# One front sequence for projections and counts, other edge batches per stage, and normalisation inside the SAGE stage

## The diff under test

Projections and counting become one phase without a barrier between them. TensorE, VectorE and ScalarE go through the six units of the down projection, the ten tiles of projected rows and then the ten tiles of counts. VectorE makes the first four one-hot rows of a tile ahead of the edge steps of the tile before. GpSimd starts its gathers when all projected rows are stored. The edge batches stepped by VectorE become 12, 52 and 20, and GpSimd's part of a phase now ends five batches earlier than before, so that it gathers no batch which a later phase steps. In the second layer the normalisation goes into the SAGE stage: each tile is normalised, turned and multiplied by the first slab of `w_neigh` in one pipeline.

```diff
-COUNT_BATCHES = 24
-SLAB_BATCHES = 6
-MIX_END = COUNT_BATCHES + SLAB_BATCHES * (D // (2 * HD))
+COUNT_BATCHES = 12
+EDGE_AFTER = (("q", 0), ("kv", 1), ("kv", 4), ("kv", 7), ("q", 1), ("q", 2))
+MIX_SLABS = D // (2 * HD)
+MIX_END = COUNT_BATCHES + len(EDGE_AFTER) * MIX_SLABS + MIX_SLABS // 2
...
+FRONT = [("u", u) for u in range(KH * len(CHUNKS))] + [("x", t) for t in range(T)] + [("c", t) for t in range(T)]
+
+def front_phase(nc, act_hi, act_lo, rms, weights, xl, xr, loops, fill, ident, at, deg_inv, heavy, counts, edges):
...
+            @block.sync
+            def _(sp):
+                fill.issue(sp, 10)
+                for t in range(T):
+                    sp.wait_ge(s_xo, t + 1)
+                    for j, x in enumerate((xl, xr)):
+                        move_rows(sp, x[t * R:(t + 1) * R, :], out[:, t % 2, j, :], s_row_st[t % 2])
+                fill.issue(sp, len(fill.left))
...
             @block.gpsimd
             def _(pool):
-                edges.gpsimd(pool, 0, COUNT_BATCHES)
+                for h in range(2):
+                    pool.wait_ge(s_row_st[h], LANDED * T)
+                edges.gpsimd(pool, 0, COUNT_BATCHES - AHEAD)

             @block.vector
             def _(dve):
+                def sources(lo, base, i):
+                    for j in range(TURN):
+                        q = (lo + i) * (TURN // 2) + j // 2
+                        dve.wait_ge(s_used, TURN * (base + i) + j + 1)
+                        dve.tensor_scalar(hot_s[:, j, :], node[:, :], ends[:, 0, j % 2, bass.ds(q, 1)], None,
+                                          ALU.is_equal).then_inc(s_hot, 1)
...
+                for kind, j in FRONT:
...
+                    else:
+                        lo, num, base = now
+                        with dve.Fori(1, num) as i:
+                            sources(lo, base, i)
+                        if j + 1 < T:
+                            now = spans(dve, j + 1)
+                            sources(now[0], now[2], 0)
+                        while todo.u < COUNT_BATCHES * max(0, j - 3) // (T - 4):
+                            todo.step()
-                for t in range(T):
-                    lo, num, base = spans(dve, t)
-                    with dve.Fori(0, num) as i:
-                        for j in range(TURN):
...
-                    while todo.u < COUNT_BATCHES * (t + 1) // T:
-                        todo.step()
...
 # mix_phase
-                    edges.gpsimd(pool, COUNT_BATCHES, MIX_END)
+                    edges.gpsimd(pool, COUNT_BATCHES - AHEAD, MIX_END - AHEAD)
...
                     if todo is not None and i < len(flat) and flat[i][1:] in EDGE_AFTER:
+                        todo.step()
+                    if todo is not None and i < len(flat) and flat[i][0] % 2 and flat[i][1] == "pair":
                         todo.step()
...
 # output_phase
-                    edges.gpsimd(pool, MIX_END, BATCHES)
+                    edges.gpsimd(pool, MIX_END - AHEAD, BATCHES)
...
-                        if todo is not None and i in ((5, 9), (1, 4, 6, 9), (1, 4, 6, 9), (2, 5, 8))[g] and todo.left():
+                        if todo is not None and i in ((2, 5, 9), (1, 4, 6, 9), (1, 4, 6, 9), (1, 4, 6, 9))[g] and todo.left():
...
 # sage_phase, VectorE (ScalarE and TensorE have the same order)
+                if new is not None:
+                    for t in range(T + 2):
+                        if t < T:
+                            new.first_half(dve, t)
+                            new.vector(dve, t)
+                        if t == 0:
+                            split(0)
+                        if 1 <= t <= T:
+                            new.remainder(dve, t - 1)
+                        if t >= 2:
+                            z_rest(t - 2)
+                    split(1)
+                else:
+                    split(0)
...
 # gps_kernel
-                            gat_project_phase(nc, *act, rms, weights, xl, xr, loops, fill)
-                        count_phase(nc, ident, at, deg_inv, heavy, counts, edges)
+                            front_phase(nc, *act, rms, weights, xl, xr, loops, fill, ident, at, deg_inv, heavy,
+                                        counts, edges)
...
-            norm_phase(nc, "norm2", xs[0], *act, ident, load=slabs[0].load)
-            sage_phase(nc, "sage0", *act, at, deg_inv, heavy, slabs[0], b0, None, hidden)
+            sage_phase(nc, "sage0", *act, at, deg_inv, heavy, slabs[0], b0, None, hidden, ident, fresh=xs[0])
```

More of the change, by code:

```diff
@@ L132, in norm_phase @@
         pt = [ph.ps(f"pt{h}", [P, 2, BANK]) for h in range(2)]
+        if counts is not None:
+            counts.pm = ph.ps("pm", [P, 2, BANK])
         s_x = ph.sems("x_in", 2)
@@ L475, in __init__ @@
         self.idx = ph.sb("idx", [P, 3, ET], I32)
+        with ExitStack() as room:
+            self.early = room.enter_context(ph.nc.sbuf_tensor("early_wd", [P, KD, HID], F32))
+            self.early_hi, self.early_lo = (room.enter_context(ph.nc.sbuf_tensor(f"early_wd_{s}", [P, KD, HID], F32R))
+                                            for s in ("hi", "lo"))
         self.gl = ph.sb("gl", [P, RING, EB, ROW], F32)
@@ L530, in diagonal @@
     def diagonal(self, pool):
-        pool.wait_ge(self.fill.s_fill, self.fill.count)
         flat = self.scores.rearrange("s h -> (s h)")
@@ L713, in count_phase @@
     TURN = HOTS_DEEP
-    with Phase(nc, "count") as ph:
-        hot_s = ph.sb("hot_s", [R, TURN, N], BF16)
-        hot_d = ph.sb("hot_d", [R, TURN, R], BF16)
-        off = ph.sb("off", [R, TURN, R], F32)
-        a_sb = ph.sb("a_sb", [R, 2, N], F32)
-        a_tr = ph.sb("a_tr", [R, T, R], F32)
-        deg = ph.sb("deg", [R, T, NC], F32)
-        over = ph.sb("over", [R, 1], F32)
-        s_over, s_heavy = ph.sem("over"), ph.sem("heavy")
-        pa = ph.ps("pa", [R, 3, BANK])
-        pt = ph.ps("pt", [R, 3, BANK])
+    with Phase(nc, "proj") as ph:
+        wd, gain, wlr, attb = weights.wd, weights.gain, weights.wlr, weights.attb
+        s_w, s_wlr, s_att = weights.s_w, weights.s_wlr, weights.s_att
+        wd_hi, wd_lo = edges.early_hi, edges.early_lo
+        wlr_hi, wlr_lo = (ph.sb(f"wlr_{s}", [P, KH, 2 * HID], F32R) for s in ("hi", "lo"))
+        d_hi, d_lo = (ph.sb(f"down_{s}", [P, KH, N], F32R) for s in ("hi", "lo"))
+        out = ph.sb("out", [R, 2, 2, ROW], F32)
+        self_ = ph.sb("self", [R, ROW], F32)
+        slope = wd[:, 0:4, :].rearrange("p (k j) n -> p k (j n)", k=KH)
+        lin = ph.sb("lin", [P, KH, 2 * HEADS], F32)
+        lin_hi, lin_lo = (ph.sb(f"lin_{s}", [P, KH, 2 * HEADS], F32R) for s in ("hi", "lo"))
+        hot_s = ph.sb("count_hot_s", [R, TURN, N], BF16)
+        hot_d = ph.sb("count_hot_d", [R, TURN, R], BF16)
+        off = ph.sb("count_off", [R, TURN, R], F32)
+        a_sb = ph.sb("count_a_sb", [R, 2, N], F32)
+        a_tr = ph.sb("count_a_tr", [R, T, R], F32)
+        deg = ph.sb("count_deg", [R, T, NC], F32)
+        over = ph.sb("count_over", [R, 1], F32)
+        bank = [ph.ps(f"bank{b}", [P, BANK]) for b in range(2)]
+        pa = ph.ps("count_pa", [R, 3, BANK])
+        pt = ph.ps("count_pt", [R, 3, BANK])
+        plin = [pt[:, i, 4 * R:4 * R + 2 * HEADS] for i in range(2)]
+        s_lin, s_lhi, s_llo, s_gain = ph.sem("lin"), ph.sem("lhi"), ph.sem("llo"), ph.sem("scaled")
+        s_whi, s_wlo, s_self = ph.sem("whi"), ph.sem("wlo"), ph.sem("self")
+        s_mm, s_hi, s_lo = ph.sem("mm"), ph.sem("hi"), ph.sem("lo")
+        s_xm, s_xo, s_row_st = ph.sem("xm"), ph.sem("xo"), ph.sems("row_st", 2)
@@ new lines, in _ @@
+                sources(now[0], now[2], 0)
+                dve.wait_ge(s_whi, 1)
+                dve.tensor_tensor(wd_lo[:, :, :], wd[:, :, :], wd_hi[:, :, :].bitcast(F32), ALU.subtract) \
+                   .then_inc(s_wlo, 1)
+                dve.wait_ge(s_whi, 2)
+                dve.tensor_tensor(wlr_lo[:, :, :], wlr[:, :, :], wlr_hi[:, :, :].bitcast(F32), ALU.subtract) \
+                   .then_inc(s_wlo, 1)
+                dve.wait_ge(s_att, 16)
+                dve.wait_ge(s_wlo, 1)
@@ L782, in targets, with turned @@
                            .then_inc(s_row, 1)
+                def turned(t):
+                    act.wait_ge(s_at, t + 1)
+                    if t:
+                        act.wait_ge(s_st, LANDED * t)
+                    for b in range(3):
+                        n = min(4, T - 4 * b)
+                        ins = act.activation(a_tr[:, 4 * b:4 * b + n, :],
+                                             pt[:, b, 0:n * R].rearrange("p (b r) -> p b r", r=R), ACT.Copy)
+                    ins.then_inc(s_sb, 1)
                 act.sem_inc(s_row, 2)
+                act.wait_ge(s_gain, KD)
+                act.activation(wd_hi[:, :, :], wd[:, :, :], ACT.Copy).then_inc(s_whi, 1)
+                act.wait_ge(s_wlr, 32)
+                act.activation(wlr_hi[:, :, :], wlr[:, :, :], ACT.Copy).then_inc(s_whi, 1)
                 act.wait_ge(counts.s_span, 1)
@@ L789, in _ @@
```

(136 more changed lines are left out.)

237 lines of the change are left out of this document (69 added, 168 removed).

## The computation

```python
xn = _layernorm(x)
x = x + GAT(xn, edge_index) + linear_attention(xn)   # L0_gnn, L0_mix
x = x + expert_choice_ffn(_layernorm(x))             # L0_ffn
xn = _layernorm(x)
x = x + SAGE(xn, src, dst) + linear_attention(xn)    # L1_gnn, L1_mix
x = x + moe_ffn(_layernorm(x))                       # L1_ffn

# GAT: xl = rms(xn) @ W_down @ Wl, xr = ... @ Wr; for each edge
#   e = sum(leaky_relu(xl[src] + xr[dst]) * att); softmax of e over the edges of dst; sum of alpha * xl[src]; @ W_up
# SAGE layer: h @ W_self + (segment_sum(h[src], dst) / deg) @ W_neigh + b
```

## The kernel as it stood

| What | us |
|---|---|
| profiled execution / its span | 3381.06 / 3379.4 |
| first to last matmul of the projections | 69.71 to 128.18 |
| counting: its first matmul to its last VectorE instruction | 136.94 to 418.81 |
| mix phase: first matmul | 441.55 |
| output phase: first GpSimd instruction, last VectorE instruction | 1031.86, 1171.52 |
| GpSimd busy, of the span | 772.1 (23%) |
| one edge batch on VectorE | 0.69 + 0.69 + 0.69 + 0.17 |

### Its profile

One profiled execution on the slowest core, in us unless ns is written; L12 is line 12 of the kernel. 1 busy time (PEld: TensorE's weight loads), 2 busy tenths in 40 slices (PEclk: granted clock), 3 DMA queues, 4 the chain that ended last, 5 costly groups with the idle time before them and its releaser, 6 DMA issues. The chain is left out here.

```text
span 3379.4 us, 51908 instructions
## 1 busy us (share of the span) xinstructions
PE 2746.8 (81%) x19156; PEld 2556.3 (76%) x19156; DVE 1633.7 (48%) x3162; ACT 964.2 (29%) x1925; POOL 772.1 (23%) x779
## 2 busy tenths in 40 slices
PE   4676677688887869648996799989999799998468
PEld 3544477688877868537885799989999789998267
DVE  6275545455555279555554422235544432226445
ACT  3254422222222055413442201023433211011033
POOL 0255556445454212202221000000000001001154
PEclk7787888788888979767998899999999899999579
DMA  9652233222226398525774411111110564124073
GB/s 223 169 135 65 69 104 85 68 75 79 71 69 190 97 234 212 148 89 136 201 199 98 128 53 44 31 52 47 54 46 29 155 174 125 56 64 128 1 246 137
DMA packets 224457, 370.52 MB, mean 110 GB/s; under 512 B 38776, under 2 KB 166136, under 8 KB 222991
## 3 DMA queue, kind: packets, MB, share of 16 engines
q1 hardware_dynamic: 187809, 286.61, 29.9%
q0 software_dynamic: 36432, 80.98, 9.5%
HBM read 279.39 MB, written 99.46 MB: 112 GB/s over the span
## 5 line engine op out<-in xcount | busy, mean ns | idle before, releaser
L313 PE MATMUL mix_bank<-mix_wkv_hi,layer_act_hi 128*125 128x256 f32 x1280 | 367.3, 287 | 21.4 <-issue 17.7
L315 PE MATMUL mix_bank<-mix_wkv_hi,layer_act_lo 128*125 128x256 f32 x1280 | 366.8, 287 | 19.0 <-issue 18.6
L314 PE MATMUL mix_bank<-mix_wkv_lo,layer_act_hi 128*125 128x256 f32 x1280 | 365.9, 286 | 14.1 <-issue 13.5
L521 POOL DMA_INDIRECT edge_gl<-xl,edge_idx x168 | 170.5, 1015 | 417.5 <-DVE edge_e L587 242.2
L313 PEld LDWEIGHTS mix_bank<-mix_wkv_hi,layer_act_hi 128*125 128x125 f32 x1280 | 244.2, 191 | 25.7 <-issue 21.1
L314 PEld LDWEIGHTS mix_bank<-mix_wkv_lo,layer_act_hi 128*125 128x125 f32 x1280 | 244.4, 191 | 20.5 <-issue 20.0
L315 PEld LDWEIGHTS mix_bank<-mix_wkv_hi,layer_act_lo 128*125 128x125 f32 x1280 | 244.4, 191 | 19.7 <-issue 19.5
L840 PE MATMUL count_pa<-count_hot_s,count_hot_d 125*125 125x416 bf16 (+1 forms) x624 | 155.7, 415 | 81.1 <-DVE count_hot_s L754 60.5
L840 PEld LDWEIGHTS count_pa<-count_hot_s,count_hot_d 125*125 125x125 bf16 x624 | 101.2, 169 | 136.2 <-DVE count_hot_s L754 74.5
L528 POOL DMA_INDIRECT scores<-edge_e,edge_idx x168 | 173.1, 1030 | 131.5 <-DMA scores<-edge_e,edge_idx 86.8
L313 PE MATMUL out_bank<-out_w_hi,layer_act_hi 128*125 128x256 f32 x640 | 185.7, 290 | 10.2 <-DVE layer_act_lo L1699 7.9
(11 more groups left out here) (522 smaller groups left out, 7552.9 us busy)
## 6 DMA issues: line engine op xcount, KB each, us to landing
ffn_raw<-in_L_ffn_w_dram SPq DMA_DIRECT2D x16, 2048.0 KB
scores<-targets_hole SPq DMA_DIRECT2D x40, 546.9 KB
gat_sc<-scores SPq DMA_DIRECT2D x10, 2187.5 KB
block_raw<-in_L_ffn_W_dram SPq DMA_DIRECT2D x16, 1024.0 KB
mix_raw<-in_L_mix_w_qkv_dram SPq DMA_DIRECT2D x24, 512.0 KB
sage_cnt<-at SPq DMA_DIRECT2D x20, 546.9 KB
out_part<-mixt SPq DMA_DIRECT2D x16, 625.0 KB
norm_x<-x SPq DMA_DIRECT2D x20, 448.0 KB
```

Of the source, the lines that this page charges most:

```text
L313: pe.matmul(out, lhs[0], rhs[0], start=first, stop=False)
L314: pe.matmul(out, lhs[0], rhs[1], start=False, stop=False)
L315: return pe.matmul(out, lhs[1], rhs[0], start=False, stop=last)
L521: pool.indirect_dma_start(buf[:, slot, j, :], None, x, self.at(row, EB * b + j)).then_inc(self.s_g[slot], 16)
```

## Measured

The edit cost 1.6% of the run time.

After the change the kernel took 3427.88 us (median, 3415.09 to 3437.86), beside 3373.01 us for the kernel before: a ratio of 1.0162, 95% interval 1.014 to 1.0185. The forecast was 3380 us with 3425 as its upper end.

The account below looks back on a forecast made before the run. The prediction gave each place its own bound: VectorE's one-hot rows in the counting, VectorE's chains in the second layer, GpSimd's gathers and scatters in the output phase. -50 - 10 + 5 + 60 = +5 us, about 3380; range 3325 to 3425.

Parts of the forecast that it names:

- Four more steps in the mix phase cost about 5: Mix phase: four more edge-batch steps there were to add about 5 us.
- The output phase, 60 us later: Output phase: GpSimd's gathers and scatters were to end at an estimated 1230 us, some 60 us later, delaying the GAT softmax.
- The front, 50 us shorter: Projections and counting, up to the mix phase: expected about 50 us shorter.
- twelve VectorE steps of 2.24 us: Counting: the change takes away twelve of VectorE's 24 edge-batch steps of 2.24 us, 27 us.
- a barrier of 9 us: Front: the barrier after the projections goes, with 9 us of idle time in TensorE.
- a shorter tail of GpSimd: End of the front: GpSimd's tail before the mix phase gets shorter; no separate size given.
- if TensorE's waits for one-hot rows vanished: Counting: if waits for VectorE vanish wholly, front 75 us shorter; part of the faster case at about 3335 us, chance 0.39.
- The SAGE stage, 10 us shorter: Second layer, first statistics to first SAGE tile, 81.7 us before: overlapping normalisation and first product saves about 10 us.
- The sum of +5 us: Whole kernel: -50 front, -10 second layer, +5 mix, +60 output gives +5 us, about 3380 us.

## Afterwards

### Why the prediction was wrong

The cause. The change made the kernel 1.6% slower (3427.9 us against 3373.0) because GpSimd no longer gathers five edge batches ahead at the end of a stage. With that alone put back, and all else of the change kept, the kernel took 3369.5 us, a ratio of 1.0008 (0.9979 to 1.0037). The five batches of backlog cost in two ways. At the start of the mix phase they make a run of 34 indirect DMAs (gathers and scatters) issued without a pause, and while it goes on TensorE starts 30 matmuls in 31.4 us, where it had started 85 in the 12 us before. With the handover put back the mix phase was 44 us shorter, 41.6 of them by its 450th matmul; with the backlog kept and GpSimd made to rest 3 us ahead of every second batch, TensorE reached that matmul 27 us earlier. In the output phase they are 30 more indirect DMAs on GpSimd, whose last scatter ends the phase, 132 instead of 102, and VectorE waits 68.1 us for gathers instead of 21.0. That was 38 us; at 3.82 us for three, 30 of them are an estimated 38.

Point by point:

- **"Four more steps in the mix phase cost about 5."** This step failed. The four steps themselves were sized rightly: with the handover put back, 52 batches cost 7.7 us more there than 48. But the mix phase lost 42 us, because the forecast charged the missing handover to the output phase alone. The same five batches are missing at the start of the mix phase, and the forecast put what a run of indirect DMAs does to TensorE at nothing. A run of that kind stood in the trace of the kernel before: 29 matmuls in 39 us from 567 to 606.
- **The output phase, 60 us later, because GpSimd must issue 20 batches of gathers and 26 of scatters.** What it counted was right, and a term it left out failed. The forecast took 198 us from the start of the phase to the last scatter; it was 239.5. GpSimd's 132 indirect DMAs with the gaps between them took 169.8 us, and the scatters' waits for the one before them 35.9: together 205.7, close to the forecast. The other 33.2 us are scatters that waited for scores, and the forecast had taken the scores to be there in time. 29.1 of the 33.2 us came after the last gather, when VectorE was behind: it had waited 17.2 and 28.5 us for two products while TensorE was slowed by a run of 31 indirect DMAs from 1149.7 to 1188.8. With six rests on GpSimd in that phase the products were done at 1178 us, the waits for scores fell to 2.9 us, and GpSimd's scatters went on to 1212; the rests themselves took 15.1 us, and the kernel got no faster (1.0178 against 1.0162). What the slowed TensorE costs this phase is therefore an estimate only, 19 to 30 us. The phase came out 100.5 us longer up to the softmax; in the traces with the parts put back one by one, 38 us go with the handover and 66 with the eight batches moved into it.
- **The front, 50 us shorter: twelve VectorE steps of 2.24 us, a barrier of 9 us, a shorter tail of GpSimd.** It was 75 us shorter, which the forecast had held possible if TensorE's waits for one-hot rows vanished; they only halved. The reason was another than the sum gave. With the merged front kept but 24 batches stepped in the counting as before, the mix phase began at 436.9 us, as good as at the 437.7 of the kernel before: merging and barrier gave 1 us, less than the scatter of single executions. Nearly all of the gain is the twelve batches, and they were worth 6.3 us each (313.1 against 237.1 us from the first counting matmul to the mix phase), not 2.24. With twelve batches fewer, TensorE's waits for one-hot rows fell from 52.1 to 23.3 us and its "issue" waits from 38.7 to 17.6. An edge batch costs the counting more than VectorE's busy time for it.
- **The SAGE stage, 10 us shorter.** Right in the trace: 71.9 us from the first statistics to the first SAGE tile, where it had been 81.7. In the whole time it is not seen: the kernel that keeps only the merged front and this stage took 0.9993 (0.9963 to 1.0023) of the kernel before.
- **The sum of +5 us.** It came out at +55. Front and output missed by about 25 down and 40 up, the mix phase by 37 up. Moving the twelve batches, the part of the change on which most of the sum rested, is neutral with the handover in place: 70.0 us less in the front, 7.7 more in the mix and 65.8 more in the output phase. Slower was the outcome to which the forecast gave the highest chance (0.47), but on a sum that lacked the slowed TensorE and the backlog of the mix phase.

What stays open: why a batch costs the counting 6.3 us is not taken apart further; the traces show waits for one-hot rows and "issue" waits, both halved. The old batches without the handover were not run, so what the handover is worth there is not known. The stage times are of single executions, and their sum for the handover (79 us) is larger than the difference of the medians (58).

### What to carry to other kernels

When a producer on another engine works ahead of its consumer, the work done ahead at the end of a stage is what the next stage starts on: taking it away turns hidden time into a backlog at the one moment when nothing hides it, and each stage that follows pays anew (44 us in the mix and 38 in the output phase here). Price a batch that moves by the stages it leaves and enters, with the engine that sets the end of each, not by its busy time on one engine: here 6.3 us in the counting, where VectorE's busy time was 2.24. And look in the trace for stretches in which an engine waits on "issue" while another one issues DMAs without a pause: they belong to the price list before anything is moved.

### What the runs showed of the hardware that was not expected

While GpSimd issues indirect DMAs back to back, about 1 us each with 0.30 us between, TensorE goes on nearly as usual for the first 12 us and then nearly stops, until some microseconds after the run ends. This held in the kernel before (29 matmuls in 39 us, from 567 to 606) and three times in the kernel after (30 in 31.4 us, 35 in 40 us from 527 to 567, 33 in 40 us from 1150 to 1190). The waits carry the name "issue", and no semaphore stands behind them. TensorE's timeline in the kernel before:

```profile
584.21 0.37 PE L314 MATMUL mix_bank<-mix_wkv_lo,layer_act_hi 128*125 128x256 f32 x1 [2.46 <-issue]
587.04 0.37 PE L315 MATMUL mix_bank<-mix_wkv_hi,layer_act_lo 128*125 128x256 f32 x1 [2.46 <-issue]
589.13 0.37 PE L313 MATMUL mix_bank<-mix_wkv_hi,layer_act_hi 128*125 128x256 f32 x1 [1.72 <-issue]
```

The granted clock read 0.50 to 0.54 in these stretches (1.2 GHz for most or all of them) and 1.00 (2.4 GHz) in the first 12 us of the runs at 378 and 555 us. It does not account for them: a matmul takes 0.37 us and the gap before it 2.46. Nor do the DMA engines look full, with a share of 0.26 to 0.29. Rests of 3 us on GpSimd, ahead of every second batch, cut 64 us out of the mix phase of the kernel before, and the kernel took 3299.5 us (ratio 0.9838, interval 0.9791 to 0.9884).

The records of the DMA queues suggest a reason, which does not hold. The page of the kernel after has two queues of kind "instruction":

```profile
q8 instruction: 142, 2.33, 0.3%
q14 instruction: 75, 0.61, 0.1%
```

q8's packets are 16384 bytes each. Their times in the kernel before, around the run of 40 indirect DMAs (555.0 to 606.1):

```
481.94  502.07  518.87  535.47  555.36  614.57  630.41
```

One every 16 to 20 us, and then none for 59.2 us, until the run is over. In the kernel after there is none between 1138.46 and 1200.72, around the run that ends at 1188.8. The Trainium skill, page "Runtime: NRT & Kernel Launch", section "Instruction fetch mechanics", says that each engine's instruction memory is refilled in blocks of 16 KiB, 256 instructions, over a DMA queue of the sequencer's own, and that the cost is mostly hidden. The packets of q8 have that size; by that page TensorE's 19156 matmuls and as many weight loads would take an estimated 150 blocks, beside the 142 that q8 moved. So one could think that the run of indirect DMAs holds this refill back and TensorE starves for instructions.

The traces speak against it. In the kernel before, TensorE began 248 matmuls and weight loads between the packets at 555.36 and 614.57, and 260, 256, 256, 258 and 264 between the other neighbours of the list. So the packets keep step with TensorE's own progress, and the gap of 59.2 us is what a slow TensorE leaves. From 611.53 on its matmuls again start 0.21 us apart, before the next packet comes. And in the changed kernel with rests in the output phase alone, whose mix phase still begins with a run of 34 indirect DMAs (363.0 to 406.2), a packet came at 400.58, and the matmuls after it still started 2.8, 2.8 and 3.5 us apart. That TensorE slows in such runs and that rests undo it is shown; what holds it up stays open.
